# A vision transformer layer on one core: the loop over passes of four pipeline steps written out as straight code

## The chip, the core and the metric

The kernel runs on one core of a Trainium2 chip. Time is device time of one execution in microseconds (us). Five engines work side by side, each with a stream of instructions of its own: TensorE (PE: matrix products and transposes into PSUM; PEld in the profile is its weight load), VectorE (DVE), ScalarE (ACT), GpSimd (POOL) and SyncE (SP, which here issues most DMAs). They meet only at semaphores: an instruction raises one, another waits until it has reached a value.

## What is computed

The reference is one layer over 64 images: patches with four shifted copies become 196 tokens of 192 numbers; then causal attention with 12 heads and a relative term; then a second block in which three "experts" (one with a convolved query, one with extra global keys that the causal mask leaves without effect here, one plain) are mixed by a gate that keeps the best two of three.

```python
h = concat(images, four shifted copies) as 14 x 14 patches @ W + b      # (64, 196, 192)
h = h + attention(layernorm(h))        # 12 heads of 16, causal, softmax
h = h + ffn(layernorm(h))              # 3 causal attentions of 64, weighted by the top-2 gate, projected
```

## The kernel before

The first block of the program, some 214 us, makes the tokens of all images with matrix products and stores them to HBM as `h_tokens`. It has loops of its own, which the change leaves alone.

The second block runs the two attention blocks as a pipeline over images. The work on one image is cut into stages: NEXT (load and first layer norm statistics), A (queries, keys, values), B (scores of the heads in four groups, for their row maxima), C (the scores again, exponentials, product with the values), DE (output projection, second layer norm, queries and keys of the experts) and F (the experts' softmax, gate, final projection). In step n, stage s works on image n - s, so that up to six images are under way, each in another stage. There are 64 + 4 = 68 steps. Each engine's program is its own list of pieces of the stages, in an order written out by hand and the same in each step; it waits on semaphores that count up through the whole run, so that the value waited for depends on the image: image number times counts per image plus a constant (`Step.wait`, line 148; `Step.wait_bank`, line 157, for the PSUM banks; `Order.wait`, line 190, for an engine's waits on its own last result).

The step numbers come from the generator `steps`. It gives two passes of four steps (QUAD = 4) as plain code, then a hardware loop `Fori` over passes 2 to 14 (52 steps, in a body of four), then the last pass and the drain (8 steps) as plain code. In the plain code the image number is a Python number and each wait has a constant. In the loop `i` is a register of the engine, and each value waited for is worked out by register instructions ahead of the wait. Every engine has this loop, and at the end of each of the 13 passes it counts, compares and branches.

The pieces that matter below, with their lines: PE starts a step of the loop with `y1`, six transposes of the attention's output (line 931, `W<-yT`); further on, `d1` transposes the second layer norm's result `xn2` (line 778, `W<-xn`), for which it waits for ACT's `apply_second` (line 1114), which waits for POOL's `deviation` (lines 654, 655 and 657: the reciprocal root, minus the mean, and the product of the two), which waits for DVE's statistics. After those statistics DVE's own list goes on with the third group of row maxima (`max_b`, line 1296) and then `qk_rests` (line 1320), a subtraction over 96 x 784 elements.

Of the kernel before, what the change touches and what calls it, by code (L numbers as in the profile page):

```python
# [12 lines left out]
IMAGES = 64  # L13
# [70 lines left out]
NEXT, A, B, C, DE, F = -1, 0, 1, 2, 3, 4  # L84
LAST = F
QUAD = 4
PRE = 2
TURNS = IMAGES // QUAD

# [28 lines left out]
class Step:  # L119
# [3 lines left out]
        self.i, self.u = i, u  # L123

    def active(self, stage):
        return not isinstance(self.i, int) or 0 <= QUAD * self.i + self.u - stage < IMAGES

    def image(self, stage):
        return self.i * QUAD + (self.u - stage)
# [12 lines left out]
    def wait(self, eng, sem, name, stage, count=None, back=0):  # L142

        n = self.image(stage + back)
        if isinstance(n, int) and (n < 0 or n >= IMAGES):
            return
        per = COUNTS[name]
        eng.wait_ge(sem[name], n * per + (per if count is None else count))

    def wait_bank(self, eng, sem, bank, segment):  # L150

        users = BANK_USERS[bank]
        at = [x[0] for x in users].index(segment)
        for name, stage, counter, count, back in [(*x, 0) for x in users[:at][::-1]] + [(*x, 1) for x in users[::-1]]:
            n = self.image(stage + back)
            if not isinstance(n, int) or 0 <= n < IMAGES:
                eng.wait_ge(sem[counter], n * COUNTS[counter] + count)
                return

def steps(eng):

    for i in range(PRE):
        for u in range(QUAD):
            yield Step(i, u)
    with eng.Fori(PRE, TURNS - 1) as i:
        for u in range(QUAD):
            yield Step(i, u)
    for u in range(QUAD + LAST):
        yield Step(TURNS - 1 + u // QUAD, u % QUAD)  # L170

class Order:
# [19 lines left out]
def vit_tower(nc, xt, xe, xc, wtok, ttab, t128, out):  # L193
    ctx = ExitStack()
    with ctx:
# [386 lines left out]
        def wait_ready(eng, st, name, stage, count=None, back=0):  # L582
            st.wait(eng, sem, name, stage, count, back)
# [4 lines left out]
        with nc.Block() as block:  # L588
            @block.sync
            def _(sp):  # L590
                def tokens(st, stage):
                    return h_dram[st.image(stage)].rearrange("(b g) c d -> (g c) b d", b=2)

                def load_h(st):
                    k = st.slot(NEXT, 2)
                    wait_ready(sp, st, "xn_ready", NEXT, back=2)
                    sp.dma_start(ha[:, k], tokens(st, NEXT)).then_inc(h_in[k], 16)

                def load_hr(st):
                    k = st.slot(C, 2)  # L600
                    wait_ready(sp, st, "h2_ready", C, back=2)
                    sp.dma_start(hr[:, k], tokens(st, C)).then_inc(hr_in[k], 16)

                PAIRS = list(enumerate(zip((0, 0, 0, 1, 1, 2), (0, 1, 2, 0, 1, 0))))

                def stacks(st, part, ready):

                    k, j = st.slot(A, QUAD), st.slot(A, 2)
                    wait_ready(sp, st, ready, A)
                    for b, sides in PAIRS:  # L610
                        for stack, its_part, at in zip((qstack, kstack), sides, (0, 2 * T)):
                            if its_part == part:
                                sp.dma_start(stack[b * HD:(b + 1) * HD, k], parts[:, j, part, at:at + 2 * T]
                                             ).then_inc(stack_in[k], 16)

                def maxima(st):
                    wait_ready(sp, st, "mT_ready", B)
                    sp.dma_start(qstack[STACK:STACK + PARTS, st.slot(B, QUAD)], mT[:, st.slot(B, 2), :]
                                 ).then_inc(mrow_in[st.slot(B, QUAD)], 16)

                def store(st):
                    k = st.slot(F, 2)
                    wait_ready(sp, st, "res_ready", F)
                    sp.dma_start(out[st.image(F)].rearrange("(b p) d -> p b d", b=2), res[:, k]
                                 ).then_inc(res_out[k], 16)

                load_h(Step(0, -1))
                for st in steps(sp):
                    if st.active(NEXT):
                        load_h(st)  # L630
                    if st.active(C):
                        load_hr(st)
                    if st.active(A):
                        wait_ready(sp, st, "st_ps", A, back=QUAD)
                        stacks(st, 0, "qk_hi")
                        stacks(st, 1, "qk_mid")
                        stacks(st, 2, "qk_lo")
                    if st.active(B):
                        maxima(st)
                    if st.active(F):  # L640
                        store(st)
                for k in range(2):
                    sp.wait_ge(res_out[k], IMAGES // 2 * 16)

            @block.gpsimd
            def _(pool):
# [12 lines left out]
                def deviation_first(st):  # L659
                    deviation(st, NEXT, vare, mv, rstd, shift, "var_ready", "rstd_ready", "xn_ready", own["dev"])  # L660
# [19 lines left out]
                def lows(st):  # L680

                    k = st.slot(A, 2)
                    n = st.image(A + 2)
                    if not isinstance(n, int) or n >= 0:

                        pool.wait_ge(stack_in[st.slot(A + 2, QUAD)], st.turn(A + 2) * 192 + 192)
                    wait_ready(pool, st, "qk_mid", A)
                    nc.gpsimd.tensor_tensor(parts[:, k, 2, :], qkrest[:, :], parts[:, k, 1, :], ALU.subtract  # L688
                                            ).then_inc(sem["qk_lo"], 1)
# [51 lines left out]
                    split(fnegative[:, :, :], fmrest[:, :, :], fmparts, "fm_parts", o)  # L741

                deviation_first(Step(0, -1))
                for st in steps(pool):
                    full = {stage: st.active(stage) for stage in (NEXT, A, B, C, DE, F)}
                    if full[F]:
                        split_f(st)
                    if full[DE]:
                        bias_first(st)
                    if full[C]:  # L750
                        causal_c(st, 0)
                    if full[NEXT]:
                        deviation_first(st)
                    if full[C]:
                        causal_c(st, 1)
                    if full[DE]:
                        deviation_second(st)
                    if full[F]:
                        causal(st, F, fprobs, "fexp", "fmasked")
                    if full[A]:  # L760
                        lows(st)
                    if full[C]:
                        causal_c(st, 2)
                    if full[B]:
                        split_b(st)
                    if full[C]:
                        causal_c(st, 3)
                    if full[DE]:
                        bias_last(st)

            @block.tensor
            def _(pe):
# [264 lines left out]
                                                 ident16[0:TB, 0:TB])  # L1037
                    mm.then_inc(sem["fmT_ps"], 1)

                for st in steps(pe):  # L1040
                    full = {stage: st.active(stage) for stage in (A, B, C, DE, F)}
                    if full[DE]:
                        y1(st)
# [65 lines left out]
            def _(act):  # L1109
# [71 lines left out]
                def highs(st):  # L1181
                    k = st.slot(A, 2)
                    n = st.image(A + 2)
                    if not isinstance(n, int) or n >= 0:

                        act.wait_ge(stack_in[st.slot(A + 2, QUAD)], st.turn(A + 2) * 192 + 192)
                    wait_ready(act, st, "qk_sum", A)
                    copy(parts[:, k, 0, :], qksum[:, :]).then_inc(sem["qk_hi"], 1)
# [5 lines left out]
                def max_rows(st):  # L1194
                    wait_ready(act, st, "mT_ps", B)
                    n = st.image(B + 2)
                    if not isinstance(n, int) or n >= 0:

                        act.wait_ge(mrow_in[st.slot(B + 2, QUAD)], st.turn(B + 2) * 16 + 16)
                    copy(mT[:, st.slot(B, 2), :], X16[0:PARTS * HEADS, 0:T]).then_inc(sem["mT_ready"], 1)  # L1200
# [14 lines left out]
                    nc.scalar.activation(gate[:, to, :, :], gate[:, x, :, :], ACT.Exp).then_inc(sem[done], 1)  # L1215

                apply_first(Step(0, -1))
                for st in steps(act):
                    full = {stage: st.active(stage) for stage in (NEXT, A, B, C, DE, F)}
                    if full[A]:  # L1220
                        turned_in(st, A, Z[:, 0], "xnT_ps", "xnT_ready", xnT)
# [31 lines left out]
                    if full[B]:  # L1253
                        max_rows(st)
# [8 lines left out]
            def _(dve):  # L1263
# [196 lines left out]
                def residual_last(st):  # L1460
                    k = st.slot(F, 2)
                    n = st.image(F + 2)
                    if not isinstance(n, int) or n >= 0:

                        dve.wait_ge(res_out[k], st.pair(F + 2) * 16 + 16)
                    wait_ready(dve, st, "fin_ps", F)
# [2 lines left out]
                                            ).then_inc(sem["res_ready"], 1)  # L1469

                norm_first_stats(Step(0, -1))
                for st in steps(dve):
                    full = {stage: st.active(stage) for stage in (NEXT, A, B, C, DE, F)}
                    if full[F]:
                        max_e(st)
# [151 lines left out]
```

## Time and profile before

| | |
|---|---|
| time, median of 3 runs | 2063.84 us (2044.25 to 2077.14) |
| the profiled execution's own time | 2056.5 us |
| its span, first to last instruction | 2054.8 us |
| granted TensorE clock, mean over the span | 0.901 |
| instructions executed | 50082 |

The span is some 1.7 us under the execution's own time. The granted clock is the share of full speed (2.4 GHz) that TensorE was allowed; it has two levels here, 1.0 and 0.5 (1.2 GHz), and a mean between them says how much of a stretch was spent at which. "Issue" as the cause of idle time means that the engine waited for nothing that the profile shows. Register, branch and semaphore instructions are not shown as busy time.

### The profile page before, as it was taken

What the parts mean: (1) busy time and instruction counts of PE and PEld (TensorE: products, weight loads), DVE (VectorE), ACT (ScalarE), POOL (GpSimd) and SP (SyncE); (2) the same over time, 40 slices, a digit from 0 to 9 for tenths busy, and PEclk for the clock granted to TensorE, in tenths of its full rate; (3) what the DMA queues carried; (4) which work ended last, traced back from release to release, by engine and by line L of the source; (5) the groups of instructions that cost most, each with busy time, mean ns of one, the idle gap of its engine ahead of it and who ended that gap; (6) DMA issues with size and microseconds to landing.
All of it is one profiled execution on the core that took longest, in us unless ns stands there. A gap on an engine that the chain in (4) does not pass through costs nothing.

```text
span 2054.8 us, 50082 instructions
## 1 busy us (share of the span) xinstructions
PE 1813.6 (88%) x16884; PEld 1583.5 (77%) x16884; DVE 1253.7 (61%) x3943; ACT 894.7 (44%) x2113; POOL 887.8 (43%) x2318
## 2 busy tenths in 40 slices
PE   7999479999898989989898989898989899899987
PEld 7999367878787877878777878787878788777875
DVE  7311346667566656767576757676775567677653
ACT  0000145555354545545454545454544445455542
POOL 2000145555345444545354545454544444455451
PEclk9999679988888888999899989998998879999996
DMA  7777122112121111112121212121211211122110
GB/s 293 248 250 264 50 56 55 49 52 55 38 55 46 49 44 47 54 50 60 38 61 50 55 52 59 47 58 50 55 50 46 55 46 49 44 59 57 50 28 10
DMA packets 149125, 145.32 MB, mean 71 GB/s; under 512 B 19857, under 2 KB 143761, under 8 KB 144529
## 3 DMA queue, kind: packets, MB, share of 16 engines
q1 hardware_dynamic: 134736, 132.40, 21.9%
q10 hardware_dynamic: 14144, 9.64, 1.5%
q8 instruction: 156, 2.56, 0.5%
q14 instruction: 89, 0.72, 0.1%
HBM read 64.00 MB, written 19.27 MB: 41 GB/s over the span
## 4 chain that ended last, share of the span: by engine, by line
issue 31%; PE 24%; POOL 22%; ACT 5%; DVE 5%; POOLq 1%; SPq 1%; DMA 0%; DVEq 0%; ACTq 0%
PE Z L782 8%; POOL probs L673 6%; PE W L782 5%; PE X L782 4%; POOL rstd L654 3%; PE W L855 3%; ACT xn L1114 2%; POOL hr L695 2%; POOL shift L657 2%; POOL h L702 2%; PE W L778 2%; ACT parts L1111 2%; PE Y L782 2%; ACT probs L1128 2%; PE W L931 1%
## 5 line engine op out<-in xcount | busy, mean ns | idle before, releaser
L1128 ACT ACTIVATE probs<-Y 98x490 f32<-98x490 f32 (+1 forms) x512 | 245.8, 532 | 283.1 <-PE Y L782 280.0
L1296 DVE TENSOR_REDUCE mxb<-X 98x5 f32<-98x490 f32 (+1 forms) x512 | 291.9, 612 | 105.2 <-PE X L782 95.6
L654 POOL TENSOR_TENSOR rstd<-vare,mhalf 98x2 f32<-98x2 f32 x128 | 89.8, 701 | 377.9 <-DVE vare L1279 372.0
L673 POOL TENSOR_SCALAR_AFFINE_SELECT probs<-probs 98x294 f32<-98x294 f32 x512 | 217.3, 448 | 0.0
L782 PE MATMUL Y<-qstack,kstack 99*98 99x196 bf16 (+1 forms) x1536 | 162.8, 248 | 48.9 <-ACT fprobs L1120 48.9
L1330 DVE TENSOR_SCALAR conv_t<-fq,convs 64x196 f32<-64x196 f32 x64 | 38.7, 605 | 264.0 <-ACT fq L1114 264.0
L738 POOL TENSOR_TENSOR fnegative<-nought,fmx 98x6 f32<-98x6 f32 x64 | 13.3, 207 | 431.3 <-DVE fmx L1358 431.3
L782 PEld LDWEIGHTS Y<-qstack,kstack 99*98 99x98 bf16 x1536 | 133.1, 140 | 61.6 <-ACT fprobs L1120 59.0
L782 PE MATMUL Z<-xn2T,tables 128*128 128x196 f32 (+1 forms) x768 | 176.3, 412 | 0.2 <-ACT xn2T L1111 0.2
L670 POOL TENSOR_TENSOR hold<-mhalf 98x1 f32<-98x1 f32 x320 | 90.6, 283 | 191.4 <-ACT probs L1128 185.6
L782 PE MATMUL Z<-xnT,tables 128*96 128x196 f32 (+1 forms) x1024 | 171.1, 358 | 0.7 <-ACT xnT L1111 0.7
L782 PE MATMUL X<-maskn,ident 98*98 98x294 bf16 (+2 forms) x704 | 145.4, 297 | 28.9 <-DVE fmx L1358 12.5
L855 PE MATMUL W<-vf,fprobs 98*98 98x65 f32 x1152 | 151.5, 304 | 7.2 <-POOL fprobs L673 2.2
L855 PEld LDWEIGHTS W<-vf,fprobs 98*98 98x98 f32 x1152 | 144.6, 219 | 13.5 <-issue 13.5
L688 POOL TENSOR_TENSOR parts<-qkrest,parts 96x784 bf16<-96x784 f32 x64 | 106.9, 1670 | 102.6 <-ACT parts L1111 102.6
L782 PE MATMUL X<-kstack,qstack 96*98 96x196 bf16 (+1 forms) x1536 | 148.2, 234 | 0.0
L329 PE MATMUL Y<-weff,xts 128*128 128x192 f32 x768 | 132.2, 330 | 15.1 <-DVE weff L404 15.1
L782 PEld LDWEIGHTS Z<-xnT,tables 128*96 128x96 f32 (+1 forms) x1024 | 124.2, 170 | 26.4 <-issue 17.1
L782 PEld LDWEIGHTS Z<-xn2T,tables 128*128 128x128 f32 (+1 forms) x768 | 134.2, 229 | 8.3 <-issue 1.0
L329 PEld LDWEIGHTS Y<-weff,xts 128*128 128x128 f32 x768 | 127.7, 193 | 15.1 <-DVE weff L404 15.1
L782 PEld LDWEIGHTS X<-kstack,qstack 96*98 96x98 bf16 x1536 | 137.5, 130 | 2.3
L782 PE MATMUL W<-tables,xn2T 128*98 128x224 f32 (+1 forms) x512 | 134.1, 389 | 0.0
(157 smaller groups left out, 4078.1 us busy)
## 6 DMA issues: line engine op xcount, KB each, us to landing
qstack<-parts SPq DMA_DIRECT2D x384, 73.5 KB, 2.7
kstack<-parts SPq DMA_DIRECT2D x384, 73.5 KB, 2.7
xts<-xt SPq DMA_DIRECT2D x24, 1152.0 KB, 5.5
ha<-h_tokens SPq DMA_DIRECT2D x64, 147.0 KB
hr<-h_tokens SPq DMA_DIRECT2D x64, 147.0 KB
out<-res SPq DMA_DIRECT2D x64, 147.0 KB
h_tokens<-hos ACTq DMA_DIRECT2D x96, 96.0 KB, 3.7
xts<-xe SPq DMA_DIRECT2D x8, 1152.0 KB, 5.4
```

The costliest lines, as they stand in the source:

```text
L329: mm = nc.tensor.matmul(to, x[:, c, n], weff[:, variant(rc, cc, c), :], start=(c == 0), stop=(c == CHUNKS - 1))
L654: o.mark(nc.gpsimd.tensor_tensor(r[:, :], var[:, :], mhalf[:, :], ALU.pow))
L657: nc.gpsimd.tensor_tensor(to[:, :], to[:, :], r[:, :], ALU.mult).then_inc(sem[done], 1)
L670: nc.gpsimd.tensor_tensor(hold[:, n:n + 1], mhalf[:, 0:1], mhalf[:, 1:2], ALU.subtract)
L673: nc.gpsimd.affine_select(out=own_blocks, in_=own_blocks, compare_op=ALU.is_ge, fill=0.0, base=0, pattern=[[0, E], [1, TB]], channel_multi ...
L688: nc.gpsimd.tensor_tensor(parts[:, k, 2, :], qkrest[:, :], parts[:, k, 1, :], ALU.subtract).then_inc(sem["qk_lo"], 1)
L695: nc.gpsimd.tensor_tensor(flat(hr[:, k]), flat(hr[:, k]), flat(projbias[:, :, :]), ALU.add).then_inc(sem["hr_ready"], 1)
L702: nc.gpsimd.tensor_tensor(flat(h2[:, k]), flat(h2[:, k]), w128[0:TB, C128["wpb"]], ALU.add).then_inc(sem["h2b_ready"], 1)
L782: return nc.tensor.matmul(to, stationary, moving, start=start, stop=stop, skip_group_check=True)
L855: mm = nc.tensor.matmul(to, fprobs[:, bank, col:col + TB], vf[:, k, kb, e, :], start=(kb == 0), stop=(kb == b))
L1128: nc.scalar.activation(probs[:, g, bank, 0:USED[bank]], Y[0:TB, bank, 0:USED[bank]], ACT.Exp).then_inc(sem["cexp"], 1)
L1296: nc.vector.tensor_reduce(mxb[:, g, 5 * bank:5 * bank + blocks], X[0:TB, bank, 0:blocks * TB].rearrange("p (n j) -> p n j", n=blocks), AX_ ...
```

## The change

The generator `steps` no longer takes the engine and opens no loop: it gives all 68 steps with Python numbers. So each of the five engines' programs is written out in full, each wait has a constant, and the tests for "is the image number a Python number" go. Which pieces a step holds, their order on each engine, the buffers and the semaphores stay as they are.

```diff
-PRE = 2
 TURNS = IMAGES // QUAD
...
     def active(self, stage):
-        return not isinstance(self.i, int) or 0 <= QUAD * self.i + self.u - stage < IMAGES
+        return 0 <= self.image(stage) < IMAGES
...
-def steps(eng):
-
-    for i in range(PRE):
-        for u in range(QUAD):
-            yield Step(i, u)
-    with eng.Fori(PRE, TURNS - 1) as i:
-        for u in range(QUAD):
-            yield Step(i, u)
-    for u in range(QUAD + LAST):
-        yield Step(TURNS - 1 + u // QUAD, u % QUAD)
+def steps():
+
+    for n in range(IMAGES + LAST):
+        yield Step(n // QUAD, n % QUAD)
...
-                for st in steps(pe):
+                for st in steps():
```

On PE, at the entry of the loop and in its first instructions (the transposes `y1`, then those of `xn`), the program before has these rows; REGISTER_ALU and ISA are register arithmetic and separate waits.

```order
L782 MATMUL X<-fqk2,across 98x98
L782 MATMUL X<-across,fqk2 98x98
L166 UNCONDITIONAL_BRANCH
L166 ISA
L157 REGISTER_ALU [waits gl_ready]
L148 ISA [waits res_ready]
L931 MATMUL W<-w128,yT 98x128 [waits y_read]
L931 MATMUL W<-w128,yT 98x128 x5
L148 REGISTER_ALU [waits y_read]
L778 MATMUL Z<-w128,xn 128x98 [waits xn_ready]
```

At the same step the changed program has on PE:

```order
L775 MATMUL X<-fqk2,across 98x98
L775 MATMUL X<-across,fqk2 98x98
L924 MATMUL W<-w128,yT 98x128 [waits y_read,res_ready,gl_ready]
L924 MATMUL W<-w128,yT 98x128 x5
L771 MATMUL Z<-w128,xn 128x98 [waits xn_ready,y_read]
```

The branch and the register instructions are gone, the waits stand on the matrix instructions themselves, and the matrix work is the same, seven lines further up in the file.

On DVE, in a loop step before, from the end of the second layer norm's statistics to the third group of maxima and `qk_rests`:

```order
L1277 BN_AGGR mv2<-stat2 98x2 x2
L190 REGISTER_ALU
L1279 TENSOR_SCALAR vare2<-mv2 98x2 [waits own_norm2]
L148 REGISTER_ALU
L1296 TENSOR_REDUCE mxb<-X 98x5 [waits m_parts,s_ps]
L1296 TENSOR_REDUCE mxb<-X 98x4
L1320 TENSOR_TENSOR qkrest<-qksum,parts 96x784 [waits qk_lo,qk_hi,qk_sum]
```

The same stretch of a step of the changed program on DVE:

```order
L1270 BN_AGGR mv2<-stat2 98x2 x2
L1272 TENSOR_SCALAR vare2<-mv2 98x2 [waits own_norm2]
L1289 TENSOR_REDUCE mxb<-X 98x5 [waits m_parts,s_ps]
L1289 TENSOR_REDUCE mxb<-X 98x4
L1313 TENSOR_TENSOR qkrest<-qksum,parts 96x784 [waits qk_lo,qk_hi,qk_sum]
```

Here the register instruction between the statistics and the maxima is gone; nothing else moved.

## Rows read from the trace of the kernel before

**Rows 1.** The page: busy time by engine, DMA queues of kind instruction (packets, MB, share).

```profile
PE 1813.6 (88%) x16884; PEld 1583.5 (77%) x16884; DVE 1253.7 (61%) x3943; ACT 894.7 (44%) x2113; POOL 887.8 (43%) x2318
...
q8 instruction: 156, 2.56, 0.5%
q14 instruction: 89, 0.72, 0.1%
```

**Rows 2.** Stretches: length; busy (instructions) by engine; granted clock; DMA share, GB/s.

```profile
409.95:1860.37 1450.42, 1303.26 (x12741) 1121.76 (x12741) 963.21 (x3016) 725.16 (x1716) 713.39 (x1872) 0.90 0.19 51
...
466.15:493.66 27.51, 26.11 (x246) 22.49 (x246) 18.63 (x58) 14.00 (x33) 13.71 (x36) 0.88 0.19 51
...
1361.55:1385.75 24.20, 22.80 (x247) 19.49 (x246) 19.27 (x58) 13.88 (x33) 13.71 (x36) 1.00 0.21 58
```

**Rows 3.** Timeline of PE where a pass of the loop begins.

```profile
1306.39 0.87 PE L931 MATMUL W<-w,yT 128*98 128x128 f32 x3 [2.31 <-issue]
1309.64 0.80 PE L931 MATMUL W<-w,yT 128*98 128x128 f32 x3 [2.38 <-issue]
```

**Rows 4.** The waits: who waited for what, us in total, times, longest.

```profile
PE W L931 <- issue: 59.9, 24, 2.9
```

**Rows 5.** Stretches: first steps of passes 3 to 14, two of twelve and their sum.

```profile
1306.39:1337.37 30.98, 26.09 (x245) 22.79 (x246) 17.77 (x58) 13.99 (x33) 13.72 (x36) 0.84 0.14 37
...
1640.08:1674.69 34.61, 29.39 (x245) 25.30 (x245) 16.27 (x55) 13.99 (x33) 13.72 (x36) 0.75 0.11 29
...
sum 397.13, PE 338.51 PEld 293.70 DVE 204.31 ACT 167.94 POOL 164.65; mean PE 28.21 PEld 24.48 DVE 17.03 ACT 14.00 POOL 13.72
```

**Rows 6.** Stretches: steps of the plain code, four ahead of the loop, four behind it.

```profile
304.69:329.36 24.67, 22.43 (x245) 19.40 (x246) 18.29 (x58) 13.76 (x33) 13.78 (x36) 1.00 0.15 40
329.36:357.36 28.00, 25.88 (x247) 22.57 (x246) 17.10 (x58) 14.00 (x33) 13.76 (x36) 0.88 0.19 52
357.36:385.16 27.80, 25.68 (x246) 22.49 (x246) 16.89 (x58) 14.00 (x33) 13.75 (x36) 0.88 0.18 51
385.16:409.95 24.79, 22.66 (x247) 19.48 (x246) 18.31 (x58) 13.76 (x33) 13.77 (x36) 1.00 0.20 55
...
1860.37:1886.67 26.30, 24.21 (x246) 20.92 (x246) 17.68 (x58) 13.99 (x33) 13.76 (x36) 0.94 0.20 55
1886.67:1914.40 27.73, 25.61 (x247) 22.46 (x246) 16.89 (x58) 14.00 (x33) 13.77 (x36) 0.88 0.19 51
1914.40:1939.20 24.80, 22.66 (x247) 19.47 (x246) 18.32 (x58) 13.76 (x33) 13.77 (x36) 1.00 0.20 56
1939.20:1965.55 26.35, 24.23 (x247) 21.05 (x246) 16.20 (x52) 13.13 (x31) 12.70 (x33) 0.94 0.18 49
```

**Rows 7.** Timelines of POOL, DVE, ACT and PE in the loop step 1811.93 to 1836.12.

```profile
1822.71 0.69 POOL L654 TENSOR_TENSOR rstd<-vare,mhalf 98x2 f32<-98x2 f32 x1 [2.28 <-DVE vare L1279]
...
1823.64 0.20 POOL L657 TENSOR_TENSOR shift<-shift,rstd 98x2 f32<-98x2 f32 x1
...
1823.68 0.97 DVE L1320 TENSOR_TENSOR qkrest<-qksum,parts 96x784 f32<-96x784 f32 x1
...
1823.87 0.98 ACT L1114 ACTIVATE xn<-h,shift,rstd 98x192 f32<-98x192 f32 x2 [0.77 <-POOL shift L657]
...
1825.00 0.53 PE L778 MATMUL W<-w,xn 98*128 98x98 f32 x4 [0.34 <-ACT xn L1114]
```

**Rows 8.** The same instructions in the plain-code step 1914.40 to 1939.20.

```profile
1925.24 0.69 POOL L654 TENSOR_TENSOR rstd<-vare,mhalf 98x2 f32<-98x2 f32 x1 [2.34 <-DVE vare L1279]
...
1926.17 0.97 POOL L657 TENSOR_TENSOR shift<-shift,rstd 98x2 f32<-98x2 f32 x1
...
1926.13 0.96 DVE L1320 TENSOR_TENSOR qkrest<-qksum,parts 96x784 f32<-96x784 f32 x1
...
1927.18 0.98 ACT L1114 ACTIVATE xn<-h,shift,rstd 98x192 f32<-98x192 f32 x2 [1.55 <-POOL shift L657]
...
1928.31 0.53 PE L778 MATMUL W<-w,xn 98*128 98x98 f32 x4 [1.20 <-ACT xn L1114]
```

More of the change, by code:

```diff
@@ L144, in wait @@
         n = self.image(stage + back)
-        if isinstance(n, int) and (n < 0 or n >= IMAGES):
+        if not 0 <= n < IMAGES:
             return
@@ L155, in wait_bank @@
             n = self.image(stage + back)
-            if not isinstance(n, int) or 0 <= n < IMAGES:
+            if 0 <= n < IMAGES:
                 eng.wait_ge(sem[counter], n * COUNTS[counter] + count)
                 return
-def steps(eng):
-    for i in range(PRE):
-        for u in range(QUAD):
-            yield Step(i, u)
-    with eng.Fori(PRE, TURNS - 1) as i:
-        for u in range(QUAD):
-            yield Step(i, u)
-    for u in range(QUAD + LAST):
-        yield Step(TURNS - 1 + u // QUAD, u % QUAD)
+def steps():
+    for n in range(IMAGES + LAST):
+        yield Step(n // QUAD, n % QUAD)
 class Order:
@@ L627, in _ @@
                 load_h(Step(0, -1))
-                for st in steps(sp):
+                for st in steps():
                     if st.active(NEXT):
@@ L683, in lows @@
                     n = st.image(A + 2)
-                    if not isinstance(n, int) or n >= 0:
+                    if n >= 0:
                         pool.wait_ge(stack_in[st.slot(A + 2, QUAD)], st.turn(A + 2) * 192 + 192)
@@ L743, in _ @@
                 deviation_first(Step(0, -1))
-                for st in steps(pool):
+                for st in steps():
                     full = {stage: st.active(stage) for stage in (NEXT, A, B, C, DE, F)}
@@ L1038, in e2 @@
                     mm.then_inc(sem["fmT_ps"], 1)
-                for st in steps(pe):
+                for st in steps():
                     full = {stage: st.active(stage) for stage in (A, B, C, DE, F)}
@@ L1183, in highs @@
                     n = st.image(A + 2)
-                    if not isinstance(n, int) or n >= 0:
+                    if n >= 0:
                         act.wait_ge(stack_in[st.slot(A + 2, QUAD)], st.turn(A + 2) * 192 + 192)
@@ L1196, in max_rows @@
                     n = st.image(B + 2)
-                    if not isinstance(n, int) or n >= 0:
+                    if n >= 0:
                         act.wait_ge(mrow_in[st.slot(B + 2, QUAD)], st.turn(B + 2) * 16 + 16)
@@ L1217, in _ @@
                 apply_first(Step(0, -1))
-                for st in steps(act):
+                for st in steps():
                     full = {stage: st.active(stage) for stage in (NEXT, A, B, C, DE, F)}
@@ L1462, in residual_last @@
                     n = st.image(F + 2)
-                    if not isinstance(n, int) or n >= 0:
+                    if n >= 0:
                         dve.wait_ge(res_out[k], st.pair(F + 2) * 16 + 16)
@@ L1471, in _ @@
                 norm_first_stats(Step(0, -1))
-                for st in steps(dve):
+                for st in steps():
                     full = {stage: st.active(stage) for stage in (NEXT, A, B, C, DE, F)}
```

## The prediction

> **What bounds the kernel now.** I read the page first: PE is busy 88% of the span and everything else at most 61% [rows 1], so the time is the length of PE's list plus the holes in it. The first 214 us and the ends of the pipeline are plain code already and stay as they are. What can change is the stretch of the 52 loop steps, 1450.42 us of the 2054.8 [rows 2], a mean of 27.89 us a step.
>
> Then I cut this stretch into steps at PE's first transpose of each. The steps are not alike. An ordinary loop step takes 24.20 us if TensorE is granted full clock throughout, and 27.51 us if the granted clock is 0.88 over it, that is, if it falls to half for a part of the step [rows 2]. The first step of a pass is much longer: the twelve that follow a jump back take 397.13 us together, 33.09 us each, at a granted clock of 0.75 to 0.84 [rows 5]. Their beginning shows why: PE stands still for 2.31 us, does three transposes, and stands still again for 2.38 us, both times with nothing that it waits for [rows 3]. That is found at every jump back, 24 times, 59.9 us in all [rows 4], and no other step has it, nor has the plain code behind the loop. PE's pause also comes before a fall of the clock, which is the rest of the 33.09 us.
>
> So there are three things to price: the pause at the jump, the register arithmetic, and what both do to the clock.
>
> **The pause at the jump.** The loop body is far too long to be kept: the queues of kind instruction moved 2.56 + 0.72 = 3.28 MB for 50082 executed instructions [rows 1], 65 bytes for each one executed, whereas if the body were read once and kept, they would have moved about a third of that (16 + 4 of 68 steps, an estimate). So the code streams in from memory in both kernels, and the jump is what interrupts the stream. Written out, there are no jumps: 12 x 5.0 us = 60 us of pauses go. Behind them the next thing that PE waits for is what it waits for in each plain-code step, and that is measured below. The other engines have the same jumps; what these cost is inside the long first steps, and goes with them.
>
> The Trainium skill says the same of the mechanism ("Runtime: NRT & Kernel Launch", Instruction fetch mechanics): fetching is sequential, a taken branch to code outside the held window stalls until it has been fetched, and passing from one block of code to the next in a straight line is mostly hidden. By that rule the pauses vanish altogether; the trace agrees so far as no plain-code step shows one.
>
> **The register arithmetic, which hid something.** One would expect fewer instructions to mean a shorter step. The trace says the contrary. A plain-code step with the clock at 1.00 takes 24.79 or 24.80 us [rows 6], an ordinary loop step 24.20 [rows 2]: the plain code is 0.6 us slower. The two timelines show where. In both, POOL's product for the second layer norm (line 657) comes 0.93 us after its root (line 654). In the loop step DVE's subtraction over 96 x 784 elements (line 1320) comes 0.97 us after that root, just behind the product, which takes 0.20 us [rows 7]. In the plain-code step DVE, which has no register instruction to get through ahead of its row maxima, is there after 0.89 us, just ahead of the product, and this then takes 0.97 us, as long as the subtraction itself [rows 8]. ACT starts 0.77 us later for it, and PE's wait for ACT grows from 0.34 to 1.20 us, of which 0.6 us shows in the length of the step. Three loop steps of each pass win this race (39 steps), so the change costs 39 x 0.6 = 23 us here.
>
> The Trainium skill has a rule that speaks against this change ("SBUF — State Buffer", section on the two separate sides): VectorE with two SBUF inputs and GpSimd take a shared port pair as an exclusive lock, whoever starts first has it for the whole instruction. The two timelines agree with it, 0.20 against 0.97 us. By the rule alone, the order of start decides, and written out it is DVE first in each step.
>
> **The clock.** This is the uncertain term, and the largest. I take it from the seven plain-code steps with all stages at work that follow each other in two chains [rows 6]: 28.00, 27.80, 24.79 ahead of the loop, 26.30, 27.73, 24.80 behind it, and 26.35 after these (a few of the next image's instructions are missing there). Three kinds: no fall, 24.8 us; one short fall (granted 0.94), 26.3; one long fall (0.88), 27.7 to 28.0. The fall comes after the step's two holes at PE. The length of a step sets where the next one's holes fall against the chip's own watch on the engine, so the kinds follow each other in a pattern: after a full-clock step comes a fallen one in each case (24.67 then 28.00, 24.80 then 26.35), and after a fallen step at most one more. The bounds: strict alternation of no fall and a short one, (24.80 + 26.30) / 2 = 25.55; and the plain mean of the six complete steps, 159.42 / 6 = 26.57. I take 25.8, near the lower: in the later chain the step after a full-clock one has the short fall (26.35), as pairs that repeat would have it, and I let a long fall (27.73) come in once in nine steps: (8 x 25.55 + 27.73) / 9 = 25.79. That is a choice; the six-step mean is the other end.
>
> **The sum.** Written out, the 52 steps take 52 x 25.8 = 1341.6 us against 1450.42: 108.8 us less. Seen by parts: the twelve first steps go from 397.1 to 309.6 (-87.5: the pauses that lie in them, the slow clock behind them, the delays of the other engines); the other forty from 1053.3 to 1032 (-21: the twelve first halves of the pause, counted to the step before, some -29, and falls of the clock that go, some -15, against +23 from POOL's late product). The rest of the program, 604 us, keeps its code, so the profiled execution of 2056.5 us would become 1947.7. The median of before is 7.3 us over its profiled execution, and the three runs are spread over 33 us, as falls of the clock would spread them; I carry a little of that over and say **1950 us**, 5.5% less. The ends of the clock's bound give 2056.5 - (1450.4 - 52 x 25.55) = 1934.7 and 2056.5 - (1450.4 - 52 x 26.57) = 1987.7.
>
> **Rivals.**
> The code does not stream in fast enough (slower than before). All five engines now read only ahead. There are 156 packets in the larger instruction queue, 16 KB each [rows 1], 156 x 1450 / 2055 = 110 of them in the 52 steps. If each held PE up by one pause such as at the jump, 2.35 us [rows 3], that would be +259 us on the 1948: some 2207. It decides as soon as more than 109 / 2.35 = 46 of them are exposed. Against it: plain-code steps, and the last three steps of each pass, stream in the same code with none. I give it 3%.
> Each step falls (no measurable change). If every step had a long fall, 52 x 27.8 = 1445.6, only 5 us less: 2052. For it: loop steps do run in such a row, of 27.4 to 27.5 us, ahead of 640 us. Against it: in plain code two falls in a row were followed by a full-clock step both times. A middle case of 27.2 a step gives 2021. Together 6%.
> The pause is hidden by something else (the change does nothing): 2056. Against it: PE is the bound and no record overlaps the pause. 1%.
> POOL still wins the race and the clock stays up (faster still). With 24.2 us in each step, 52 x 24.2 = 1258.4, that is 1865. The margin is 0.04 us on either side [rows 7, 8], so a small shift could turn it; but each plain-code step shows the 1.20 us wait. With some falls it would be 1865 to 1920. I give it 6%.
>
> **How the numbers follow.** 84% for the forecast: 1950, its range 1925 to 1995, the two ends above with 7 to 10 us on each side for where the rest of the program meets the clock. No more than 2 in 10 lie outside it, so it is the range. About 2% is what a measurement of this kernel tells from no change (the three runs alone spread over 1.6%). Faster by over 2% means under 2022: the forecast, the fast rival and a tail of the falling case, 0.91; within 2%: 0.06; slower: 0.03.
>
> **What the profile of the changed kernel would show.** No pause of PE with cause "issue" at the first transposes (line 924), of the 24 now. PE's mean step between its first transposes 25.8 us, single ones 24.8, 26.3 and 27.8, none over 29. The granted clock over the 52 steps up from 0.90 to about 0.94. POOL's line 650 (657 now) at 0.97 us in each step for the second layer norm, PE's wait for ACT's `xn` there 1.2 us each time, some 75 us over the 64 images. The same matrix instructions, about 3000 fewer instructions in all, and the same 3.1 to 3.3 MB of code. I would be wrong with the sum if the clock keeps falling in each step; with the mechanism if pauses show up at other places.

## The result and the profile after

The changed kernel takes 1949.77 us, the median of 4 runs (1948.38 to 1956.9), against 2068.11 us for the kernel before in its 4 runs (2044.25 to 2077.14). The ratio is 0.947, 95% interval 0.938 to 0.956: 5.3% faster. The forecast was 1950. Beside the median, the spread is new: 9 us instead of 33. A ratio, here and below, compares only executions within some 1.5% of the fastest of their kernel in the same comparison, so it is not the quotient of the medians.

The page of the changed kernel: span, busy time by engine, and the instruction queues (packets, MB, share).

```profile
span 1948.1 us, 46825 instructions
...
PE 1744.6 (90%) x16884; PEld 1529.2 (78%) x16884; DVE 1215.9 (62%) x3943; ACT 891.9 (46%) x2113; POOL 890.3 (46%) x2318
...
q8 instruction: 130, 2.13, 0.5%
q14 instruction: 93, 0.76, 0.1%
```

Against [rows 1]: the same 16884 matrix products are busy for 69 us less, with not one fewer. That fits the clock, which rose from 0.90 to 0.95 over the 52 steps: in the rows below PE is busy for 22.65 us in a step at full clock and for 25.53 us in one with a long fall. 3257 fewer instructions were executed.

The stretches that answer to [rows 2, 5, 6] (length; busy by engine; granted clock; DMA share, GB/s): all 52 steps that used to be the loop, then three in a row as they come now.

```profile
407.76:1752.87 1345.11, 1235.83 (x12742) 1068.81 (x12741) 923.49 (x3017) 722.56 (x1716) 715.82 (x1872) 0.95 0.20 55
1546.79:1574.44 27.65, 25.53 (x246) 22.39 (x245) 16.89 (x58) 13.99 (x33) 13.76 (x36) 0.88 0.19 51
1574.44:1599.23 24.79, 22.65 (x246) 19.46 (x245) 18.31 (x58) 13.76 (x33) 13.78 (x36) 1.00 0.20 55
1599.23:1625.58 26.35, 24.23 (x247) 21.08 (x246) 17.28 (x58) 13.99 (x33) 13.75 (x36) 0.94 0.20 55
```

The 52 steps went from 1450.42 us to 1345.11, that is 105.3 of the 106.7 us between the spans; the mean step is 25.87 us. Each step is of one of the three kinds of the plain code: 23 with no fall of the clock (24.8 us on the mean), 21 with a short one (26.3), 8 with a long one (27.8). Nothing like the 33.09 us after a jump [rows 5] is left; the longest is 28.0. Each fall of the clock in these steps begins 13.2 to 15.9 us into its step, that is, within or behind the second of PE's two holes (they end at 11.3 and 13.9 us, see below).

The waits of PE that answer to [rows 4], who waited for what, us, times, longest. The row `W <- issue` at the first transposes (now line 924) is not in the list any more, and this one has grown:

```profile
PE W L771 <- ACT xn L1107: 74.7, 63, 2.0
```

The timelines of the step that begins at 1803.96, POOL, DVE, ACT and PE, as in [rows 7, 8]:

```profile
1814.80 0.69 POOL L647 TENSOR_TENSOR rstd<-vare,mhalf 98x2 f32<-98x2 f32 x1 [2.34 <-DVE vare L1272]
...
1815.24 0.59 PE L775 MATMUL Y<-qstack,kstack 99*98 99x196 bf16 x6 [0.69 <-ACT fprobs L1113]
...
1815.69 0.96 DVE L1313 TENSOR_TENSOR qkrest<-qksum,parts 96x784 f32<-96x784 f32 x1
1815.73 0.97 POOL L650 TENSOR_TENSOR shift<-shift,rstd 98x2 f32<-98x2 f32 x1
1816.74 0.98 ACT L1107 ACTIVATE xn<-h,shift,rstd 98x192 f32<-98x192 f32 x2 [1.55 <-POOL shift L650]
...
1817.86 0.53 PE L771 MATMUL W<-w,xn 98*128 98x98 f32 x4 [1.20 <-ACT xn L1107]
```

It is the picture of [rows 8]: DVE starts 0.89 us after POOL's root, 0.04 us ahead of POOL's product, which then takes 0.97 us. So it goes in 50 of the 52 steps; in the other two the product takes 0.20 us, and these take 24.33 us. PE's two holes stand here too: 0.69 us ahead of the third score group of stage C, and 1.20 us ahead of the transposes of `xn2`.

### The profile page after: what moved, and what is told of

The parts are those of the page before. It is cut to its first block, busy times and chain, and to the rows that moved or that the text cites. A ratio compares the mean times of both kernels' runs of the same rounds, so it can differ in the third digit from the quotient of the medians.

```text
span 1948.1 us, 46825 instructions
## 1 busy us (share of the span) xinstructions
PE 1744.6 (90%) x16884; PEld 1529.2 (78%) x16884; DVE 1215.9 (62%) x3943; ACT 891.9 (46%) x2113; POOL 890.3 (46%) x2318
## 4 chain that ended last, share of the span: by engine, by line
PE 62%; DVE 10%; issue 7%; POOL 6%; ACT 2%; SPq 1%; DMA 0%; DVEq 0%; POOLq 0%; ACTq 0%
PE Z L775 22%; PE W L775 15%; PE X L775 10%; PE W L848 6%; PE Y L775 5%; PE W L771 4%; DVE fmx L1351 4%; POOL shift L650 3%; POOL rstd L647 2%; DVE stat L1264 2%; ACT xn L1107 2%; DVE h L1450 2%; PE X L887 1%; DVE mv L1270 1%; SPq L606 1%
## 5 line engine op out<-in xcount | busy, mean ns | idle before, releaser
L775 PE MATMUL Y<-qstack,kstack 99*98 99x196 bf16 (+1 forms) x1536 | 158.5, 244 | 43.0 <-ACT fprobs L1113 43.0
L1323 DVE TENSOR_SCALAR conv_t<-fq,convs 64x196 f32<-64x196 f32 x64 | 25.1, 393 | 250.6 <-ACT fq L1107 250.6
L775 PE MATMUL X<-maskn,ident 98*98 98x294 bf16 (+2 forms) x704 | 141.4, 290 | 28.8 <-DVE fmx L1351 13.9
L775 PE MATMUL Z<-xnT,tables 128*96 128x196 f32 (+1 forms) x1024 | 162.4, 347 | 0.7 <-ACT xnT L1104 0.7
L775 PE MATMUL X<-kstack,qstack 96*98 96x196 bf16 (+1 forms) x1536 | 143.0, 229 | 0.0
L775 PEld LDWEIGHTS Z<-xnT,tables 128*96 128x96 f32 (+1 forms) x1024 | 118.3, 164 | 24.1 <-issue 15.8
L848 PE MATMUL W<-vf,fprobs 98*98 98x65 f32 x1152 | 130.9, 277 | 2.5 <-POOL fprobs L666 2.4
L775 PEld LDWEIGHTS X<-kstack,qstack 96*98 96x98 bf16 x1536 | 131.9, 126 | 1.1
L848 PEld LDWEIGHTS W<-vf,fprobs 98*98 98x98 f32 x1152 | 125.8, 194 | 3.0 <-issue 3.0
L775 PE MATMUL W<-tables,xn2T 128*98 128x224 f32 (+1 forms) x512 | 124.1, 365 | 0.0
L663 POOL TENSOR_TENSOR hold<-mhalf 98x1 f32<-98x1 f32 x320 | 62.6, 196 | 124.1 <-ACT probs L1121 119.2
```

The costliest lines, as they stand in the source:

```text
L663: nc.gpsimd.tensor_tensor(hold[:, n:n + 1], mhalf[:, 0:1], mhalf[:, 1:2], ALU.subtract)
L775: return nc.tensor.matmul(to, stationary, moving, start=start, stop=stop, skip_group_check=True)
L848: mm = nc.tensor.matmul(to, fprobs[:, bank, col:col + TB], vf[:, k, kb, e, :], start=(kb == 0), stop=(kb == b))
```

## The experiments

The theory: a jump back costs pauses on all engines and a fall of the clock behind PE's; register arithmetic costs nothing on the path; the lost port race (POOL's product and DVE's subtraction want the same port, and the later one waits) costs 0.6 us a step; and the clock falls because of PE's holes. The rivals for each are in the expectations. The kernel before ran at medians of 2068 to 2100 us in the four comparisons, 2031 to 2143 in single runs, so each kernel is judged by its ratio to the runs of before beside it, and, where a rival ran in the same comparison, by the medians of the two. To be read against the change, which has 0.947 (0.938 to 0.956) and, once more as `after_again` on another chip, 0.960 (0.953 to 0.966).

### Which part of the loop costs: `one_pass`, `long_body`, `hinted`

`one_pass` keeps thirteen loops, each of one pass: branches without a jump back.

```diff
-    with eng.Fori(PRE, TURNS - 1) as i:
-        for u in range(QUAD):
-            yield Step(i, u)
+    for first in range(PRE, TURNS - 1):
+        with eng.Fori(first, first + 1) as i:
+            for u in range(QUAD):
+                yield Step(i, u)
```

> Thirteen loops of one pass each, one behind the other: the branch into a loop and the compare and branch at its end stay, 13 each on every engine, but none of them goes back, and since the pass number is known the waits have constants. Theory 1 (only a jump back to code that is not held costs anything): like the straight code, 1940 to 1965 us, no pause at the first transposes. Rival (any branch drains or stalls the engine): a pause at each of the 13 passes, 2000 to 2075 us.

Measured: 1953.94 us (1950.76 to 1956.94), ratio 0.945 (0.934 to 0.957). It is the changed kernel again, with constant waits and no pause at the first transposes: the branches by themselves cost nothing.

`long_body` is its complement: the register arithmetic stays (in 48 of the 52 steps), and all jumps back but one go.

```diff
-    with eng.Fori(PRE, TURNS - 1) as i:
-        for u in range(QUAD):
-            yield Step(i, u)
+    with eng.Fori(0, 2) as r:
+        for k in range(6):
+            for u in range(QUAD):
+                yield Step(r * 6 + (PRE + k), u)
+    for u in range(QUAD):
+        yield Step(TURNS - 2, u)
```

> The loop of before with a body of six passes run twice: register arithmetic for the waits of 48 steps as before, but one jump back instead of twelve. Theory 1 (jumps cost, register arithmetic does not): one pair of pauses at PE's first transposes, some 5 us in all; DVE stays late in 48 steps, so the port race is won and steps at full clock take 24.2 us; the falls of the clock are open, 24.2 to 27.4 us a step, 1890 to 2010 us. Rival (register arithmetic is what the straight code saves): 2030 to 2075 us, steps at full clock longer than 24.8 us.

Measured: 1955.29 us (1954.16 to 1956.46), ratio 0.944 (0.935 to 0.953). Of its waits, and of its 52 steps:

```profile
PE W L934 <- issue: 5.6, 2, 3.4
```

```profile
409.47:1757.87 1348.40, 1256.96 (x12741) 1081.90 (x12740) 965.39 (x3016) 724.11 (x1716) 713.87 (x1872) 0.94 0.20 55
```

One jump, one pair of pauses, and 1348.4 us for the steps against 1345.1 for the straight code. So 102 of the 105 us come with taking away eleven of the twelve jumps, and on balance constant waits bring nothing that these runs can tell. It is a balance: with register waits the port race is won in most steps, and such a step at full clock takes 24.18 us, but 19 steps have a long fall or a longer one, against 8.

```diff
-    with eng.Fori(PRE, TURNS - 1) as i:
+    with eng.bass.Fori(PRE, TURNS - 1, engines=OrderedEngineSet([eng.engine]), hint_back_edge=True) as i:
```

> The loop of before is kept, registers and jumps too; the only addition is one branch prefetch hint at the head of each pass on every engine. Theory 1 (the pause at the jump is the fetch of the code at the loop's head, and the register arithmetic costs nothing on the path): PE's pauses with cause issue at its first transposes, 59.9 us in 24 before, are gone or under 10 us; loop steps keep the port race won (24.2 us at full clock), so the time is at or under that of the straight code, 1900 to 1960 us. Rival (the pause is the work of the jump itself, or of the register arithmetic at the head of a pass): pauses stay at about 60 us and the time at 2045 to 2075 us.

Measured: 1978.55 us (1959.93 to 1999.37), ratio 0.960 (0.945 to 0.975).

```profile
PE W L932 <- issue: 23.5, 12, 2.2
```

Of 24 pauses with 59.9 us [rows 4], 12 with 23.5 us are left, the first of the two at each jump. Both forecasts in numbers were missed: under 10 us of pauses, and 1900 to 1960 us in all. (The profiled execution, 1959.93 us, was the fastest of the four.) Half of PE's pauses going could have another reason, that the code lies elsewhere: `loop_warm` below loses one pause of two without a hint. But DVE has a pause of its own at each jump, which the prediction did not show. Before:

```profile
DVE fmx L1358 <- issue: 30.9, 12, 2.8
```

With the hint this row is gone from `hinted`, and again from `hint_warm` against `loop_warm` (32.2 us in 12 there), while the jumps and their work stay. So the pause goes when the jump is announced, and its work is not what costs. A fetch of the target fits this, as the rule of the Trainium skill that the prediction named has it ("Runtime: NRT & Kernel Launch", Instruction fetch mechanics).

### Whose jumps: `pe_straight`, `pe_loop`

In `pe_straight` PE alone is written out, in `pe_loop` all but PE.

```diff
-                for st in steps(pe):
+                for st in straight():
```

> PE's program is written out, the other four engines keep their loops. Theory 1: PE has no pause with cause issue at its first transposes, but now meets the pauses of the others at the jump (each also about 2 to 5 us, partly covered by what PE still has queued), so that part of the loss stays: 1960 to 2030 us, with new waits of PE for ACT or DVE in the first step of a pass. Rival (the jumps of the other engines are covered entirely): 1890 to 1950 us, and as their loop steps keep DVE late, the port race is won in three steps of four.

> The complement: PE keeps its loop, the other four are written out. Theory 1: PE's pauses stay at some 60 us and the clock falls behind each of them; DVE is early in each step and POOL's product takes 0.97 us each time, so it is no better than before: 2040 to 2090 us. Rival (it is the others' jumps that cost): 1940 to 1990 us.

Measured: `pe_straight` 2032.04 us (2018.68 to 2062.24), ratio 0.980 (0.967 to 0.993); `pe_loop` 2072.64 us (2054.38 to 2098.83), ratio 1.001 (0.995 to 1.008). `pe_loop` is as theory 1 had it, `pe_straight` 2 us over the range that theory 1 gave, and far from its rival's. One gives some 2%, the other nothing, and both together 5.3%: the parts don't add up, since one engine's jump hides behind another's. The profiled execution of `pe_straight`, at 2062.24 us, was the slowest of its four and no faster than the kernel before, so it shows where PE waits and not the gain. The pauses at the first transposes are gone in it, and a little further in the same step this stands on PE and DVE:

```profile
740.12 1.27 DVE L1364 TENSOR_REDUCE fmx<-X 98x2 f32<-98x392 f32 x4 [2.64 <-issue]
...
741.44 0.48 PE L788 MATMUL X<-maskn,ident 98*98 98x294 bf16 x1 [2.30 <-DVE fmx L1364]
```

DVE pauses for 2.64 us with cause issue at its own jump, as it did before (31.5 us in 12 here, 30.9 in 12 before), and PE, which used to stand still itself at that time, waits 2.30 us for it. That step still takes 33.57 us:

```profile
737.97:771.54 33.57, 28.76 (x246) 24.71 (x246) 17.35 (x58) 14.00 (x33) 13.72 (x36) 0.80 0.16 43
```

In `pe_loop` PE's pauses are all there, and now nearly every step (50 of 52) loses the port race as well:

```profile
PE W L784 <- ACT xn L1120: 75.0, 63, 2.3
PE W L937 <- issue: 56.9, 24, 3.1
```

The larger instruction queue goes with PE's loop: 156 packets before [rows 1] and in `pe_loop`, 130 in the changed kernel, and in `pe_straight`:

```profile
q8 instruction: 131, 2.15, 0.4%
```

PE's loop has 443 executed instructions more (50082 - 49639), 0.03 MB at the 65 bytes of the prediction, but it moves 0.41 MB more. The other 0.38 MB, some 23 packets, would be two packets for each of the twelve jumps (an estimate), as many as PE has pauses there. The hint's own effect on the queues is not explained: `hinted` moved 2.61 MB in all, less than the straight code with 2.89, though it executed more instructions.

### The port race: `gate_first`

In the straight code, one exchange on DVE, so that the subtraction comes some 1.1 us later:

```diff
-                    if full[A]:
-                        qk_rests(st)
                     if full[F]:
                         gate_last(st)
+                    if full[A]:
+                        qk_rests(st)
```

> The changed kernel once more, as the measure for the others of this call, on the same chip: 1945 to 1960 us, PE's steps alternating between 24.8 and 26.3 us with now and then one of 27.7.

> The straight code with one exchange on DVE: the gate's last steps come ahead of the subtraction of 96 x 784 elements, which so starts some 1.1 us later. Theory 1 (POOL's late product is a lost race for the port that the two engines share): the product takes 0.20 us in every step, PE's wait for ACT's xn falls from 1.20 to about 0.3 us (75 to some 20 us in all), steps at full clock take 24.2 us or a little less; with what falls of the clock remain, 1865 to 1935 us. Rival (POOL is late for another reason): product stays at 0.97 us and the time at 1950.

Measured: `after_again` 1955.84 us (1950.89 to 1957.58); `gate_first` 1994.93 us (1993.68 to 1996.53), ratio 0.979 (0.973 to 0.985) against 0.960 (0.953 to 0.966). It is 2% slower than the straight code, where 1865 to 1935 us, 1 to 5% faster, was expected. The waits and two kinds of steps:

```profile
PE W L771 <- ACT xn L1107: 30.4, 63, 2.9
```

```profile
1128.69:1155.91 27.22, 25.89 (x246) 22.42 (x245) 18.58 (x58) 14.11 (x33) 12.94 (x36) 0.87 0.19 52
1155.91:1180.34 24.43, 22.84 (x247) 19.44 (x246) 19.25 (x58) 13.86 (x33) 12.95 (x36) 1.00 0.21 56
```

and POOL and DVE in the second of them:

```profile
1166.75 0.69 POOL L647 TENSOR_TENSOR rstd<-vare,mhalf 98x2 f32<-98x2 f32 x1 [2.35 <-DVE vare L1272]
1167.68 0.19 POOL L650 TENSOR_TENSOR shift<-shift,rstd 98x2 f32<-98x2 f32 x1
...
1168.75 0.96 DVE L1313 TENSOR_TENSOR qkrest<-qksum,parts 96x784 f32<-96x784 f32 x1
```

The mechanism of the race holds in each part: with the subtraction out of the way the product takes 0.19 us, PE's wait falls from 75.0 to 30.4 us, and a step at full clock takes 24.4 us instead of 24.8. And yet the kernel loses, because 44 of the 52 steps now have a long fall of the clock, where the straight code had 8. The holes are smaller (0.69 and 0.42 us, and a new one of 0.23 us in which PE waits for DVE's product `comb`), and the clock falls more often, 13.6 to 14.1 us into the step. Why is not shown. That it depends on the step's length, which decides when the holes recur, fits both kernels but was not varied by itself. A local gain of 0.4 us is turned into a loss of 0.9 us a step by the clock (the 52 steps take 1392.36 us, 26.78 on the mean, against 25.87).

### The clock: `warm2`, `gate_warm`

Both fill a hole of PE with matrix products whose result is overwritten: `warm2` seven in the straight code ahead of the transposes of `xn2`; `gate_warm` is `gate_first` with four ahead of the third score group of stage C.

```diff
+                def warm(st, n):
+                    st.wait_bank(pe, sem, "W0", "d1")
+                    for _ in range(n):
+                        nc.tensor.matmul(W[0:TB, 0, 0:TB], ident[0:TB, 0:TB], ident[0:TB, 0:TB], start=True, stop=True)
...
                     if full[DE]:
+                        warm(st, 7)
                         d1(st)
```

> The straight code with seven idle matrix products on PE (98 x 98, into a PSUM bank that the next transposes overwrite) just where it waits 1.20 us for ACT's xn; nothing is late for them if they fit into the hole. Theory 1 (the clock falls because of PE's holes): the short falls go, granted clock over the steps near 1.0, each step 24.8 to 25.0 us, 1890 to 1915 us. Rival (the falls have another cause, or so small a hole is no part of it): steps still 25.87 us on the mean, 1950 us, or over it by what the products delay.

> Both: the exchange on DVE, and four idle products in the other hole of PE, the 0.69 us ahead of the third score group of stage C. If port race and holes are both right, steps of 24.2 us at full clock throughout: 1860 to 1880 us. If the clock does not follow the holes, as gate_first.

Measured: `warm2` 1877.42 us (1876.16 to 1881.6), faster than the 1890 to 1915 expected, ratio 0.922 (0.916 to 0.928); `gate_warm` 1860.13 us (1857.59 to 1861.97), ratio 0.913 (0.907 to 0.919). The 52 steps of `warm2`:

```profile
403.73:1692.41 1288.68, 1240.24 (x13470) 1077.09 (x13469) 951.50 (x3017) 716.11 (x1716) 715.17 (x1872) 1.00 0.21 57
```

of `gate_warm`:

```profile
401.95:1668.04 1266.09, 1222.06 (x13157) 1050.04 (x13157) 1000.66 (x3017) 720.41 (x1716) 672.82 (x1872) 1.00 0.21 58
```

In both the granted clock is 1.00 in all 52 steps, each 24.8 us long in the one and 24.3 in the other. `warm2` has 728 matrix records more in these steps than the changed kernel (13470 against 12742, 14 a step, two for each of the seven products) for nothing but to be busy, and is 4% faster than it (1877.42 against 1955.84 us beside it). In its timeline they end just ahead of the transposes of `xn2`, which wait no longer than before:

```profile
1035.73 1.42 PE L976 MATMUL W<-w 98*98 98x98 f32 x14
1037.10 0.53 PE L771 MATMUL W<-w,xn 98*128 98x98 f32 x4
```

So the clock's falls go when a hole of PE is filled. `warm2` fills the one of 1.20 us and leaves 0.69; `gate_warm` fills the one of 0.69, and the other is down to 0.42 by the exchange. Filling the 0.69 with the 1.20 left was not tried, nor the same products at a place without a hole, which would tell the hole from the mere work. And now that the clock is out of it, winning the port race is worth what it looked like: 24.3 against 24.8 us. `gate_warm` is the best version here, at 0.913 of the kernel before and 4.9% under the changed kernel beside it (1860.13 against 1955.84 us).

### The price of a jump with the clock out of it: `loop_warm`, `hint_warm`

The kernel before, with four such products in each step ahead of the third score group; and the same with the hint.

```diff
+                    if full[DE]:
+                        warm(st, 4)
                     if full[C]:
                         c_group(st, 2)
```

> The kernel before with its loops, and four idle matrix products on PE in its hole of 0.63 us ahead of the third score group of stage C. This takes the clock's own play out of the ordinary steps and leaves the jumps. Theory 1: ordinary loop steps take 24.2 to 24.4 us, all at full clock; each jump costs its pause of 5.0 us, 1 to 2 us for the other engines and 2 to 4 us for the fall of the clock behind it, some 9 us; 52 x 24.3 + 12 x 9 = 1372 us for the loop steps, 1955 to 1990 us in all. Rival (the jumps cost their 5 us and no more): 1915 to 1935 us.

> The same with the branch prefetch hint at the head of each pass. Theory 1 with what the hinted loop showed (one pause of about 2 us left of the two at each jump): 12 x 3 to 5 us over steps of 24.3 us, 1895 to 1925 us. Rival (the hint does nothing but shift the clock): as loop_warm.

Measured: `loop_warm` 1971.6 us (1965.48 to 1973.88), ratio 0.952 (0.943 to 0.962); `hint_warm` 1895.44 us (1890.88 to 1899.99), ratio 0.915 (0.906 to 0.924). The 52 steps, an ordinary one and one after a jump, of `loop_warm`:

```profile
408.67:1771.69 1363.02, 1281.47 (x13157) 1107.88 (x13157) 975.56 (x3016) 722.31 (x1716) 713.63 (x1872) 0.95 0.20 54
1037.77:1070.25 32.48, 30.82 (x253) 26.71 (x254) 16.73 (x57) 13.95 (x33) 13.75 (x36) 0.75 0.13 35
1070.25:1094.43 24.18, 23.41 (x254) 20.21 (x253) 18.81 (x58) 13.89 (x33) 13.74 (x36) 1.00 0.21 58
```

Ordinary steps are at full clock; what is over 24.18 us in the 52 steps, 1363.0 - 1257.4 = 105.7 us, belongs to the twelve jumps, 8.8 us each. The pauses of PE alone explain the smaller part (the step of 32.48 us has a clock of 0.75 besides):

```profile
PE W L931 <- issue: 31.6, 12, 2.9
```

There is one now at each jump instead of two, though nothing at the jump was changed. The body has grown by 64 executed instructions (16 a step), so that its code lies elsewhere; that this is the reason is not shown. With the hint, the steps take

```profile
407.29:1699.61 1292.32, 1241.80 (x13158) 1072.01 (x13157) 980.06 (x3017) 722.90 (x1716) 711.71 (x1872) 0.98 0.21 57
1004.80:1029.84 25.04, 23.49 (x255) 20.24 (x254) 18.56 (x58) 13.74 (x33) 13.76 (x36) 1.00 0.21 56
```

70.7 us less, the first step of a pass (the second row) is down to 25.04 us where the clock doesn't fall, and no pause with cause issue is left at the first transposes. What is over 24.18 us a step is now 34.9 us, 2.9 for each jump instead of 8.8, and nearly all of it lies in the ten first steps of a pass in which the clock still falls. The loop costs little; its jump back does, if nobody announces it.

## Why the prediction was right, and where not

**The bound and the pause: right.** PE's list plus its holes was the bound, the pause of 59.9 us at the first transposes went with the jumps, and no plain-code step shows one. `long_body` and `one_pass` show that it takes a jump back, and the two kernels with the hint that announcing it helps, which speaks for the fetch. By parts, the twelve steps that used to come after a jump take 314.0 us (309.6 forecast), the other forty 1031.2 (1032).

**The other engines' jumps: named, not priced.** They were put inside the long first steps, "and go with them". They did. But DVE's pause of some 2.6 us at each jump stood in the trace, and what the others cost alone is more than half of the whole: PE written out by itself got 2% of the 5.3.

**The register arithmetic and the port race: right as a mechanism.** POOL's product at 0.97 us in 50 of the 52 steps, PE's wait at 74.7 us ("some 75"), full-clock steps at 24.8 us. The +23 us for it was a price at full clock, though, and was read as if it were a loss against a kernel that wins the race. `gate_first`, which wins it, takes 39 us more than the straight code beside it, not less.

**The clock: right in size, the term that decides, and in part luck.** 25.87 us a step against 25.8, of the same three kinds. The very code of the change had already run in the plain-code steps, so their kinds and lengths could be read off. How often each comes could not: the mean of the same six steps would have given 26.57 and 1987.7 us, and what led to 25.8 was a choice that rested on one pair of steps. The stated order ("after a fallen step at most one more") was wrong at the start, where four long falls came in a row (27.94, 28.01, 27.96, 27.64 us). Afterwards it held: a long fall at steps 28, 41 and 52, about once in twelve. Over all 52 it was 8, once in six and a half, where once in nine had been put. That a step's length sets the next one's fall is shown by no run. The sum missed by 108.8 - 105.3 = 3.5 us.

**The fast rival was wrong.** It gave 1865 us, or 1865 to 1920 with some falls, if POOL won the race "and the clock stays up". In the straight code the two did not go together: POOL winning gave 1995. The 1865 needed the clock held up by filled holes, as in `gate_warm` at 1860.

**The code volume was wrong.** 3.1 to 3.3 MB were forecast, 2.89 MB were moved: I left out what PE's jumps fetch besides the code that is executed. The other rivals did not come up: the straight code streamed in with no new pause, not every step fell, and the change did something. But the one in which each step falls was nearer than its chance said. The kernel before has ordinary loop steps of 27.4 to 27.5 us not only ahead of 640 us, as the prediction has it, but up to 849 us and again from 1555 to 1729, and in `gate_first` 44 of 52 steps fall.

## What to carry to other kernels

Where straight steps and looped steps of the same work stand in one trace, compare them one by one: the first step after a jump shows the price of the loop, and the plain steps show what comes in its place. A loop with a long body can cost a fetch at each jump on every engine, and taking it from one engine alone hardly helps; announce the jump or make the body longer before writing everything out (a body of six passes ran as fast as the straight code, 1955 us). And where PE is the bound with small holes in every step, look at the granted clock before shortening anything: a step made shorter at full clock can be longer on the mean (here 0.4 us gained, 1.3 lost in each step), and useless products in a hole can win 4%.

## What the runs showed that was not expected

- Holes of 0.69 and 1.20 us in a step of 24.8 us go with a fall of the granted clock in 29 of 52 steps; with the 1.20 filled, in none. The clock cost the changed kernel 1345.1 - 1288.7 = 56 us by comparison with `warm2`.
- Smaller holes (0.69 and 0.42 us, `gate_first`) gave more falls than larger ones: 44 long ones against 8 long and 21 short.
- The spread between runs is wide only where there are jumps and falls of the clock together: 2031 to 2143 us for the kernel before over all comparisons, 1960 to 1999 for `hinted`, but 1994 to 1997 for `gate_first` (falls, no jumps) and 1965 to 1974 for `loop_warm` (jumps, few falls elsewhere).
- A longer loop body, with 16 instructions more in each step, had one of PE's two pauses at each jump (31.6 us in 12, against 59.9 in 24). Whether the place of the code did it was not tried.
- What stays open: how the jumps of ACT, POOL, SP and DVE share the rest of the 8.8 us, which was not tried engine by engine; why the clock still falls in ten of twelve first steps of `hint_warm`; and why one pause of some 2 us at each jump outlived the hint in `hinted` and not in `hint_warm`.
